# Edge loads in turns with stores, the keys' sum on another engine, and slot matmuls with operands exchanged, in a graph layer

## The edit

Four parts. SyncE issues the loads of windows 1 to 15 at once and the others five at a time, each five after a store of `y`. The keys' feature map no longer takes its maximum and sum in one VectorE operation: ScalarE writes the positive part, and GpSimd adds the two parts. The slot matmuls exchange their operands (the values are the weights, 50 columns; the one-hot ranks move, 128 columns), so the slots come out turned; ScalarE copies them, one more matmul with an identity turns them back, and ScalarE stores them. TensorE's and ScalarE's stages are split and put in another order.

```diff
-            for w in range(1, NG):
-                load_window(w, sp.value_load(starts[0:1, w:w + 1], min_val=0, max_val=E - GE))
...
+            load_windows(1, AT_ONCE)
...
-            run(sp, NS, [(0, store_y)])
+            def more_windows(k):
+
+                return lambda: load_windows(AT_ONCE + k * BY_STEP, min(AT_ONCE + (k + 1) * BY_STEP, NG))
+
+            turns = -(-(NG - AT_ONCE) // BY_STEP)
+            run_mixed(sp, [(0, NS, store_y)], turns + 1, {**{k: more_windows(k) for k in range(turns)}, turns: load_rest})
...
+            def add_keys(s, par):
+
+                gp.wait_ge(a_kp, s + 1)
+                gp.wait_ge(a_kx, s + 1)
+                gp.tensor_tensor(kf[:, par], kf[:, par], kx[:, par], ALU.add).then_inc(p_kf, 1)
...
             def store_slots(g, par):
 
+                act.wait_ge(pe_tt, g + 1)
+                act.copy(routed[:, :, :, bass.ds(g, 1)].rearrange("p k i a -> p k (i a)"),
+                         ps[:, 7, 128:128 + 2 * NI].rearrange("p (k i) -> p k i", k=2)).then_inc(a_rv, 1)
+
+            def keep_slots(g, par):
+
                 act.wait_ge(pe_rt, g + 1)
-                act.copy(routed[:, :, :, bass.ds(g, 1)].rearrange("p k i a -> p k (i a)"),
-                         ps[:, 7, 0:2 * NI].rearrange("p (k i) -> p k i", k=2)).then_inc(a_rv, 1)
+                wait(act, pe_tt, g - 1)
+                act.copy(turned_s[:, par], ps[0:2 * NI, 7, 0:128]).then_inc(a_tt, 1)
...
-                wait(act, v_kf, s - 1)
+                wait(act, p_kf, s - 1)
 
                 act.activation(kx[:, par], ps[0:NB, 2 + par, 0:256], ACT.Relu, scale=-1.0).then_inc(a_rl, 1)
+                act.activation(kf[:, par], ps[0:NB, 2 + par, 0:256], ACT.Relu).then_inc(a_kp, 1)
...
-            run_mixed(act, [(AHEAD + 1, NS, of_pair(norm)), (LATE + 2, NG, store_slots), (AHEAD + 3, NS, kv_act), (AHEAD + 2, NS, xt_high),
+            run_mixed(act, [(AHEAD + 1, NS, of_pair(norm)), (LATE + 3, NG, keep_slots), (AHEAD + 3, NS, kv_act), (LATE + 3, NG, store_slots), (AHEAD + 3, NS, yz_act), (AHEAD + 2, NS, xt_high),
...
                 for c in range(GC):
-                    mm = pe.matmul(ps[:, 7, 0:2 * NI], ohr[par][:, c // 2, :, c % 2], vals[par][:, :, :, c].rearrange("p k i -> p (k i)"),
+                    mm = pe.matmul(ps[0:2 * NI, 7, 0:128], vals[par][:, :, :, c].rearrange("p k i -> p (k i)"), ohr[par][:, c // 2, :, c % 2],
                                    start=(c == 0), stop=(c == GC - 1))
                 mm.then_inc(pe_rt, 1)
+
+            def turn_slots(g, par):
+
+                pe.wait_ge(a_tt, g + 1)
+                pe.matmul(ps[:, 7, 128:128 + 2 * NI], turned_s[:, par], ident_b[0:2 * NI, 0:2 * NI], start=True, stop=True).then_inc(pe_tt, 1)
...
-            def kvyz(s, par):
+            def kv(s, par):
...
-                wait(pe, v_kf, s - 1)
+                wait(pe, a_kp, s - 1)
                 wait(pe, a_v, s - 1)
                 project(ps[0:NB, 2 + par, :], par, wkv_h, wkv_l).then_inc(pe_kv, 1)
+
+            def qyz(s, par):
+
                 project(ps[0:NB, 0, 256:512], par, wq_h, wq_l).then_inc(pe_q, 1)
...
-            run_mixed(pe, [(LATE + 2, NG, route), (AHEAD + 5, NS, context), (AHEAD + 3, NS, kvyz), (AHEAD + 2, NS, tr), (LATE, NG, ranks)],
-                      PEEL)
+            run_mixed(pe, [(AHEAD + 5, NS, context), (AHEAD + 3, NS, kv), (LATE + 3, NG, turn_slots), (AHEAD + 3, NS, qyz), (AHEAD + 2, NS, tr),
+                           (LATE, NG, ranks), (LATE + 2, NG, route)], PEEL)
...
-            def keys(s, par):
-
-                v.wait_ge(a_kx, s + 1)
-                wait(v, pe_cx, s - 1)
-                v.scalar_tensor_tensor(kf[:, par], ps[0:NB, 2 + par, 0:256], 0.0, kx[:, par], ALU.max, ALU.add).then_inc(v_kf, 1)
...
-                          (AHEAD + 3, NS, xt_low), (LATE, NG, hot_block), (LATE + 1, NG, sum_rank), (AHEAD + 4, NS, keys), (LATE, NG, count_own), (LATE, NG, values), (LATE + 1, NG, hot_rank), (AHEAD + 4, NS, low)],
+                          (AHEAD + 3, NS, xt_low), (LATE, NG, hot_block), (LATE + 1, NG, sum_rank), (LATE, NG, count_own), (LATE, NG, values), (LATE + 1, NG, hot_rank), (AHEAD + 4, NS, low)],
                       PEEL, {LATE - 1: first_part, LATE + 2: second_part, LATE + 9: third_part})
```

More of the change, by code:

```diff
@@ L28 @@
 LATE = 5
+AT_ONCE = 16
+BY_STEP = 5
 PEEL = 16
@@ L329, in gps_layer @@
         ohs = pb("ohs", [128, RING + TAIL, 2, 256], BF16)
+        turned_s = pb("turned_s", [2 * NI, 2, 128], BF16)
         phase.close()
@@ L336, in gps_layer @@
         p_b, pe_tr, pe_kv, pe_yz = sem("p_b"), sem("pe_tr"), sem("pe_kv"), sem("pe_yz")
-        a_kx, v_kf, a_v, a_y, v_base, pe_cx = (sem(n) for n in (
-            "a_kx", "v_kf", "a_v", "a_y", "v_base", "pe_cx"))
+        a_kx, p_kf, a_v, a_y, v_base, pe_cx = (sem(n) for n in (
+            "a_kx", "p_kf", "a_v", "a_y", "v_base", "pe_cx"))
         v_cx, v_bd, pe_ct, v_ct, pe_m, v_m = (sem(n) for n in (
@@ L347, in gps_layer @@
         g_in = [sem(f"g_in{k}") for k in range(UN)]
-        p_ve = sem("p_ve")
+        p_ve, a_kp, pe_tt, a_tt = sem("p_ve"), sem("a_kp"), sem("pe_tt"), sem("a_tt")
         s_rt, s_ew, f_st, f_ag, f_mean, f_rs, f_xf, f_tr, f_xt, f_lg, f_lb = (sem(n) for n in (
@@ L405, in _, with load_windows, load_rest @@
             sp.wait_ge(r_start, 1)
-            for w in range(1, NG):
-                load_window(w, sp.value_load(starts[0:1, w:w + 1], min_val=0, max_val=E - GE))
[L408 to L411, removed]
+            def load_windows(w0, w1):
+                for w in range(w0, w1):
+                    load_window(w, sp.value_load(starts[0:1, w:w + 1], min_val=0, max_val=E - GE))
+            def load_rest():
+                sp.dma_start(bias_sb[:], bias3.rearrange("a d -> () a d").to_broadcast([128, 3, D])).then_inc(s_w, 16)
+                sp.dma_start(wp_sb[:], wproj.rearrange("(c p) o -> p c o", p=128)).then_inc(s_w, 16)
+                sp.dma_start(rw_sb[:], rw.rearrange("(c p) o -> p c o", p=128)).then_inc(s_rt, 16)
+                sp.dma_start(rb_sb[:], rb.rearrange("n -> () n").to_broadcast([128, NE])).then_inc(s_rt, 16)
+            load_windows(1, AT_ONCE)
             def store_y(s, par):
@@ L512, in _ @@
             low_weights()
-            run_mixed(gp, [(AHEAD, NS, of_pair(root1)), (AHEAD + 4, NS, add_root), (AHEAD + 4, NS, add_exponents)], PEEL)
+            run_mixed(gp, [(AHEAD, NS, of_pair(root1)), (AHEAD + 4, NS, add_keys), (AHEAD + 4, NS, add_root), (AHEAD + 4, NS, add_exponents)], PEEL)
             gp.wait_ge(s_w, 32)
@@ L699, in kv_act, with yz_act @@
                 act.activation(qx[:, par], qx[:, par], ACT.Exp, scale=-1.0).then_inc(a_qx, 1)
+            def yz_act(s, par):
                 act.wait_ge(pe_yz, s + 1)
@@ L844, in context @@
             def context(s, par):
-                pe.wait_ge(v_kf, s + 1)
+                pe.wait_ge(p_kf, s + 1)
                 pe.wait_ge(a_v, s + 1)
```

## What the kernel has to compute

```python
xn = _layernorm(x, axis=-1)
x = x + gnn(xn, W1, b1, W2, b2, edge_index) + mix(xn[None], Wq, Wkv, Wproj, bproj)[0]
x = x + ffn(_layernorm(x, axis=-1)[None], router_w, router_b, W1, b1, W2, b2)[0]

def gnn(x, W1, b1, W2, b2, edge_index):          # dst, nbr = edge_index
    agg = segment_sum(x[nbr], dst, num_segments=n)
    mean = agg / maximum(cnt, 1.0)[:, None]
    return x @ W1.T + b1 + mean @ W2.T + b2

def mix(x, Wq, Wkv, Wproj, bproj):
    q, k = elu(q) + 1.0, elu(k) + 1.0            # per head
    D_inv = 1.0 / maximum(einsum('bhnd,bhd->bhn', q, k.sum(axis=2)), 1e-06)
    context = einsum('bhnd,bhne->bhde', k, v)
    return (einsum('bhnd,bhde->bhne', q, context) * D_inv[..., None]) @ Wproj.T + bproj
```

## Where the time went without the edit

| what | value |
|---|---|
| time, median of 3 | 1399.48 us (1398.28 to 1400.58) |
| profiled execution: time, span | 1392.07 us, 1390.2 us |
| busy: TensorE (PE), its weight loads (PEld) | 1265.4 us (91%), 1141.4 us (82%) |
| busy: VectorE (DVE), ScalarE (ACT), GpSimd (POOL) | 1127.9 us (81%), 654.6 us (47%), 342.1 us (25%) |
| granted TensorE clock, mean | 0.96 of full speed |

### Its profile

The page is one execution under the profiler, slowest core; times in us unless marked ns, Lnnn a source line. Parts: engine busy times, 40 slices in busy tenths (PEclk is TensorE's granted clock), DMA queues, the critical chain, the costliest instruction groups (busy, mean ns, idle before and its releaser), DMA issues.

```text
span 1390.2 us, 33789 instructions
## 1 busy us (share of the span) xinstructions
PE 1265.4 (91%) x9659; PEld 1141.4 (82%) x9659; DVE 1127.9 (81%) x4269; ACT 654.6 (47%) x1503; POOL 342.1 (25%) x458
## 2 busy tenths in 40 slices
PE   2368999999979999999999999999999999985995
PEld 1357788888866899999999999999999999983773
DVE  4279999999989968878888888788888888774773
ACT  2135556566522344444444444444444444433773
POOL 6023243334320001111111121111111111122775
PEclk9679999999979999999999999999999999996997
DMA  9211111111165570000000000000000000043661
GB/s 231 30 59 38 30 43 38 42 39 39 42 183 157 162 198 6 10 8 8 8 8 8 8 9 13 8 8 8 8 8 8 8 11 11 8 130 93 205 173 39
DMA packets 55609, 74.37 MB, mean 53 GB/s; under 512 B 15660, under 2 KB 37662, under 8 KB 55372
## 3 DMA queue, kind: packets, MB, share of 16 engines
q1 hardware_dynamic: 36685, 41.14, 11.1%
q0 software_dynamic: 18064, 31.41, 8.3%
q10 hardware_dynamic: 816, 1.31, 0.3%
HBM read 37.43 MB, written 40.44 MB: 56 GB/s over the span
## 4 chain that ended last, share of the span: by engine, by line
PE 75%; DVE 10%; issue 6%; DVEq 1%; POOL 1%; DMA 0%; ACT 0%; POOLq 0%; ACTq 0%
PE ps L917 22%; PE ps L918 21%; PE ps L907 9%; PE ps L826 6%; PE ps L809 6%; PE ps L1047 3%; PE ps L1056 3%; DVE ohr L1178 2%; DVE vals L1156 2%; PE ps L1037 2%; DVE den L1259 1%; DVE x_sb L1326 1%; PE ps L851 1%; PE ps L927 1%; PE ps L894 1%
## 5 line engine op out<-in xcount | busy, mean ns | idle before, releaser
L917 PE MATMUL ps<-yy,cnt_T 128*126 128x258 f32 x2450 | 662.3, 303 | 7.2 <-DVE x_sb L1326 5.8
L918 PE MATMUL ps<-yy,cnt_T 128*126 128x256 f32 x2450 | 610.5, 281 | 0.0
L735 ACT CAST cnt_T<-ps 128x512 fp32r<-128x512 f32 x625 | 358.9, 578 | 406.0 <-PE ps L907 403.1
L917 PEld LDWEIGHTS ps<-yy,cnt_T 128*126 128x126 f32 x2450 | 461.1, 188 | 16.1 <-DVE x_sb L1326 9.5
L918 PEld LDWEIGHTS ps<-yy,cnt_T 128*126 128x126 f32 x2450 | 460.9, 188 | 0.0
L1297 DVE TENSOR_SCALAR ohs<-iota_b,cols 128x256 bf16<-128x256 bf16 x1225 | 350.3, 286 | 0.0
L1296 DVE TENSOR_SCALAR oht<-iota_b,cols 128x128 bf16<-128x128 bf16 x1225 | 314.1, 257 | 10.5 <-PE ps L907 4.7
L907 PE MATMUL ps<-ohs,oht 128*128 128x256 bf16 x1225 | 237.8, 278 | 0.0
L620 POOL DMA_INDIRECT tokens_in<-x_sb,slot_u x50 | 62.3, 1246 | 326.0 <-DVE slot_u L1413 207.2
L907 PEld LDWEIGHTS ps<-ohs,oht 128*128 128x128 bf16 x1225 | 76.5, 98 | 26.4
L809 PEld LDWEIGHTS ps<-vals,ohr 128*128 128x128 bf16 x882 | 80.2, 116 | 20.8 <-DVE ohr L1178 16.3
(11 more groups left out here) (199 smaller groups left out, 1981.0 us busy)
## 6 DMA issues: line engine op xcount, KB each, us to landing
y_table<-yt SPq DMA_DIRECT2D x50, 250.0 KB
yy<-y_table POOLq DMA_DIRECT2D x6, 1792.0 KB, 12.5
tokens_in<-nobody SPq DMA_DIRECT2D x2, 5200.0 KB, 30.1
xs<-tokens_in SPq DMA_DIRECT2D x40, 260.0 KB, 2.9
x_sb<-in_x POOLq DMA_DIRECT2D x1, 4928.0 KB, 31.9
w_sb<-in_w SPq DMA_DIRECT2D x1, 2088.1 KB
w_sb<-in_w SPq DMA_DIRECT2D x1, 2048.0 KB
yy<-y_table POOLq DMA_DIRECT2D x1, 1536.0 KB, 7.6
```

The lines of the kernel that those rows point to most:

```text
L735: act.copy(cnt_T[par][:].rearrange("p t h n -> p (t h n)"), ps[:, BANK[par], 0:(256 if par == 2 else 512)]).then_inc(a_cn, 1)
L917: pe.matmul(ps[0:NB + 1, 2 + h, 0:D + 2], w, yy[:, g, D:YW], start=(first and t == 0), stop=False)
L918: mm = pe.matmul(ps[0:NB + 1, 2 + h, 0:D], w, yy[:, g, 0:D], start=False, stop=(last and g == NG - 1))
```

## Measured

The edit cost 17.3% of the run time.

The changed kernel takes 1642.61 us (median of 4 runs, 1636.12 to 1644.47) against 1400.03 us before: the ratio is 1.1725, 95% interval 1.169 to 1.176. The profiled span grew from 1390.2 to 1640.2 us.

A forecast was written before the change was run, and what follows sets the result against it. The prediction took a ring through VectorE and TensorE to bound the loop at 10.7 us a step against 6.36: 47 x (10.7 - 6.36) = 204 us lost, 31 regained, about 1570 us, range 1495 to 1650.

The forecast's parts named there:

- The direction and the ring: Loop of routing and projection: VectorE and TensorE wait for each other within one step; slower, chance 0.87.
- The ring at full clock: One loop step through TensorE and VectorE with the clock kept: 9.5 us together, 1515 us for the kernel.
- The added turn: On TensorE between first projection and slot matmuls: the matmul turning the slots back adds about 0.1 us a step.
- `values` to `xt_low`: VectorE's part of the loop step, from `values` to the end of `xt_low`: 3.48 us.
- the hand-overs: Passing work between the engines in one loop step: an estimated 0.3 us.
- The clock: TensorE idles about 3 us a loop step; clock lost every time means 12 us a step, about 1635 us; 10.7 taken.
- The gain at the start: Start of the loop: window loads no longer hold back first stores of y; ScalarE's 31.5 us wait goes, 31 regained.
- The keys' sum off VectorE: Saves VectorE about 0.4 us a loop step, but does not shorten the ring, lying in VectorE's other part.
- The other side: Loop without a closed ring: both engines free at about 6.1 us a step, about 1355 us; faster had chance 0.11.

## Review

### Why the prediction was right, and what it sized wrongly

The main cause: the slot matmuls were moved from the start of TensorE's step to its end, while VectorE's `values`, with two buffers, still waits in the same step for the slot matmuls of two windows earlier. TensorE's next projection in turn needs `xt_low` (VectorE's subtraction that makes the low part of the transposed tile), which comes behind `values` on VectorE. That closes a ring through both engines within one step: 12.28 us a step in place of 6.36. With nothing but this move the kernel before went from 1397.5 to 1647.5 us; with `values` one step later and all else of the change kept, the changed kernel fell from 1642.6 to 1392.6 us.

Point by point:

- **The direction and the ring** were right. The prediction read it from the program alone: `values` waits for `route` of g-2, `route` follows the projection on TensorE, the projection waits for `xt_low`, and `xt_low` follows the `values` of the step before on VectorE. The trace shows VectorE waiting 6 to 7 us in a step for the slot matmuls, and TensorE standing for 3.1 us until `xt_low` is done.
- **The ring at full clock** was put at 9.5 us a step and measured 10.3 (with TensorE's gap filled by matmuls without use). Two terms were too small. The slot matmuls were taken at 1.5 us, as if 50 columns of weights made them cheaper than the 1.83 us that they took before; they took 1.93. The added turn was taken at 0.1 us, but the way from the projection to the slot matmuls grew by 0.44 us (4.15 to 4.59): 0.33 of it where the turn breaks the run of projections and the matmuls on either side no longer follow each other as closely, and 0.09 just ahead of the slot matmuls. The other terms were right: `values` to `xt_low` 3.48 us, as forecast, and the hand-overs 0.31 us against 0.3.
- **The clock** is the step that was mis-sized. The prediction saw that the gap might cost the clock, put a step at 12 us if it fell each time, and took 10.7 as the likeliest. It fell in every step: from the first `values` that waits (54.52 us) to the last (625.71 us) 46 steps take 571.2 us, at a granted clock of 0.78 on the mean. Each gap of about 3.1 us is followed by projections at half speed, 1.2 GHz (granted clock 0.50), until some 3 to 6 us into the step. So the measured time lies near the prediction's figure for this case (1635 us) and not at its likeliest one (1570 us). That it lies so near is in part luck: the 12 us were made of a ring that was 0.8 us too short and a price of the clock, 2.5 us, that was 0.5 us too high (12.28 less 10.31 is 1.97). The Trainium skill, "TensorE: Matmul & The Clock Gate", section "HAM oscillation — how this bites in real kernels", describes this pattern: work in pieces with a wait between them, the clock lost at every wait and each piece started cold. The trace agrees, with 0.77 in the loop against 1.00 where the gap is filled.
- **The gain at the start** was right: 31 us forecast, 30.6 us measured with the loads in turns alone (1397.5 to 1366.9 us).
- **The keys' sum off VectorE** could give nothing, as forecast: it lay ahead of `values` in VectorE's step, where VectorE now stands for 6 to 7 us anyway. It was not measured by itself.
- **The other side**, both engines free at 6.1 us a step and 1355 us, was too hopeful even where the ring is open. That kernel takes 6.92 us a step, TensorE is busy all the time and VectorE for 94% of it, and it ends at 1392.6 us: 25.7 us behind the kernel that only loads in turns. The exchanged operands and the turn put about 0.6 us on TensorE's step: 0.44 on the way to the slot matmuls, and 0.20 on these, which hold TensorE for 1.86 us and held it for 1.66. TensorE had no such time to spare: it was busy for 49.4 of 50 us before.

The kernels in a row give the shares, from the 1397.5 us that the kernel before took beside these runs: loads in turns -30.6 us; the other parts with the ring open +25.7 us (1366.9 to 1392.6); the ring at full clock +157.9 us (to 1550.5); the clock lost in its gaps +92.1 us (to 1642.6). The steps bear out the third: 47 windows x (10.31 - 6.92) = 159 us. Measured in the traces by the end of the loop alone (at 393.5, 363.2, 387.3, 547.7 and 632.0 us) the four shares are -30.3, +24.1, +160.4 and +84.3 us; so about 7 of the 92 us that are put down to the clock lie behind the loop's end: that part took 1001.1 us with the gap filled and 1008.2 without.

Two things stay open. 11.5 of the 250 us of the span lie behind the loop, where no instruction was changed. VectorE's part behind the loop's end took 996.7 us before, 1008.2 us after and 999 to 1003 us in the four experiments; 5.3 us of the 11.5 are a longer wait for the filling of the token table in DRAM (43.48 against 38.21 us), and what made that longer is open. The profiled execution of the kernel before, at 1392.07 us, was also faster than all of its timed runs (1395.86 to 1401.25 us), which can be a part of the 11.5. And the exchange of the operands was not measured by itself, without the turn and the new home of the keys' sum.

### What to carry to other kernels

When a stage is moved within a pipelined step, write down for every buffer which step of the consumer the producer waits for: "end of step t" instead of "start of step t" is a whole step of buffering gone, and with two buffers it can tie two engines into taking turns. A ring of this kind is priced by walking it once through the timeline, and then once more with TensorE's part at half speed: here an idle stretch of 3.1 us in each round cost the clock, and one of 0.5 us did not. One lag opened the ring without undoing the change. Even so the fastest kernel measured, at 1366.9 us, is the kernel before with nothing but the loads in turns.

### What the runs showed of the hardware

Exchanging the operands, with narrower weights, did not make the slot matmuls cheaper. With 128 columns of weights and 50 moving columns, 18 matmuls held TensorE for 1.66 us (92 ns each); with 50 columns of weights and 128 moving ones for 1.86 us (103 ns each), at the same granted clock of 1.00. The weight loads, of the kernel before and of the one with `values` one step later (the last two numbers ahead of the second bar are busy us and mean ns):

```profile
L809 PEld LDWEIGHTS ps<-vals,ohr 128*128 128x128 bf16 x272 | 24.7, 116 | 6.0 <-DVE ohr L1178 4.7
...
L840 PEld LDWEIGHTS ps<-ohr,vals 128*50 128x50 bf16 x135 | 13.5, 191 | 3.0 <-issue 3.0
```

A load of 50 columns is recorded at 191 ns, one of 128 columns at 116 ns. The Trainium skill, "TensorE: Matmul & The Clock Gate", section "LDWEIGHTS (loading the stationary operand)", has the load's time go with the columns of the weights, which would be an estimated 42 ns for 50 of them; the runs show no gain from it, and the measurement decides. The exchange changed more than that width, though: the moving columns went from 50 to 128, and the weights, which lay 4 bytes apart, now lie 36 bytes apart. Which of the three makes the difference was not tried.

In the filled gap 24 matmuls with 128 columns of weights and 254 moving ones took 2.77 us, 115 ns each. Their loads are recorded at 98 ns each. In the projections of the same kernel a matmul of 256 moving columns holds TensorE for 0.12 us and one of 512 for 0.23, twice the time for twice the columns, so 115 ns is about what the moving columns take, and the loads of the filled gap add nothing that can be seen.

GpSimd's additions and VectorE's operations stretch each other when they run side by side. Timeline of the kernel with `values` one step later:

```profile
248.18 1.89 DVE L1218 TENSOR_TENSOR ohr<-rank,iota_r 128x2304 bf16<-128x2304 bf16 x1
248.82 1.85 POOL L525 TENSOR_TENSOR qf_all<-qf_all,qx 125x256 f32 x1
...
251.99 0.74 POOL L525 TENSOR_TENSOR qf_all<-qf_all,qx 125x256 f32 x1
252.04 0.94 DVE L1179 TENSOR_TENSOR ohI<-blk,iota_i 128x450 bf16<-128x450 bf16 x1
...
255.33 1.35 DVE L1218 TENSOR_TENSOR ohr<-rank,iota_r 128x2304 bf16<-128x2304 bf16 x1
...
258.81 0.39 DVE L1179 TENSOR_TENSOR ohI<-blk,iota_i 128x450 bf16<-128x450 bf16 x1
```

At 255.33 and at 258.81 GpSimd runs none of its additions: there `ohr` takes 1.35 us and not 1.89, and `ohI` 0.39 us and not 0.94. The addition took 1.85 us beside `ohr` and 0.74 beside `ohI`. The kernel before shows the same on other operations: `vals` took 0.60 us alone at 247.43 and 1.11 us beside an addition at 253.72. So work that is moved to GpSimd is not free for VectorE: with the third addition `ohr` took 1.62 us on the mean of the stretch from 250 to 300 us, against 1.35 before (200 to 300 us).
